# A fused four-layer transformer on one core: the first two layers by halves, and the last feed-forward's ternary weights made in the second layer

## What was changed

The two barriers in the front are gone, and the first two cross parts and the first feed-forward pass on each half as soon as it is done. The product-key statistics are read out of PSUM, ScalarE's Gelu moves into the pipeline over the tiles, and tile 0's maxima stand ahead of the reciprocal lengths. The moments, normalisation and transposes of the attention's first half, and the keys of its first two tiles, are made during the last steps of the first feed-forward; GpSimd does the product of a tile's step before the mask of the next. The ternary weights' absolute values, sums and thresholds are made on ScalarE, TensorE and GpSimd at the head of the product-key feed-forward, their comparisons on VectorE in its last steps, and the rest on GpSimd during the attention; they leave the third layer's experts. In the last layer the order of products and copies of the two branches is changed, and four of the six idle products are gone. The last group of weights is loaded ahead of the others.

```diff
...
-        LAYERS = (0, 1, 2)
+        LAYERS = (0,)
...
+        def half_rstd_pool(g, n, j):
+            half = slice(4 * j, 4 * j + 4)
+            g.wait_ge(var_ready, 2 * n + j + 1)
+            g.tensor_scalar(shifted[:, half], MV[:, half, 1], EPS, None, ALU.add).then_inc(own_pool, 1)
+            g.wait_ge(own_pool, 2 * n + j + 2)
+            g.tensor_tensor(rstd[:, half], shifted[:, half], minus_half[:, 0:4], ALU.pow).then_inc(std_ready, 1)
...
+        def half_moments_vector(v, o, j):
+            for t in range(4 * j, 4 * j + 4):
+                o.mark(v.bn_stats(STATS[:, t, :], x_tile(t)))
+            o.settle()
+            for t in range(4 * j, 4 * j + 4):
+                ins = v.bn_aggr(MV[:, t, :], STATS[:, t, :])
+            ins.then_inc(var_ready, 1)
+
+        def half_scaled_vector(v, n, j):
+            v.wait_ge(std_ready, 2 * n + j + 1)
+            for t in range(4 * j, 4 * j + 4):
+                v.tensor_scalar(h_tile(t), x_tile(t), MV[:, t, 0:1], rstd[:, t:t + 1], ALU.subtract, ALU.mult)\
...
         def l0x_vector(v, o):
             v.wait_ge(in_x, 16)
-            norm_vector(v, o, x_tile, h_tile, 0, meanwhile=lambda: context_mean_vector(v, o))
+            for j in range(2):
+                half_moments_vector(v, o, j)
+            context_mean_vector(v, o)
+            for j in range(2):
+                half_scaled_vector(v, 0, j)
             v.wait_ge(gate_ready, 1)
             for j in range(2):
                 v.wait_ge(l0_out, j + 1)
-                add_to_x(v, 0, j, bank[2 + j][:, :])
+                o.link(add_to_x(v, 0, j, bank[2 + j][:, :]))
+                half_moments_vector(v, o, j)
+                if j == 0:
+                    v.wait_ge(in_pack[1], 16)
+                    v.tensor_tensor(keysq, W("pk_keys"), W("pk_keys"), ALU.mult).then_inc(pk_keys, 1)
...
+            for j in range(2):
+                context_rows_tensor(pe, j)
+                half_turn_tensor(pe, 0, j)
+                if j == 1:
+                    l0x_half_tensor(pe, 0)
+            l0x_half_tensor(pe, 1)
...
+        def weights_abs_scalar(a):
+            a.wait_ge(in_pack[3], 16)
+            a.activation(wabs, weff, ACT.Abs).then_inc(b_kept, 1)
+            a.activation(pabs, peff, ACT.Abs).then_inc(b_kept, 1)
+
+        def weights_sums_tensor(pe):
+            pe.wait_ge(pk_qa, 4)
+            pe.wait_ge(b_kept, 2)
+            pe.matmul(bank[6][:, :], W("ones"), wabs, start=True, stop=True).then_inc(b_sum, 1)
+            for c in range(CHUNKS):
+                ins = pe.matmul(bank[7][:, 0:P], W("ones"), pabs[:, P * c:P * c + P], start=(c == 0), stop=(c == 3))
+            ins.then_inc(b_sum, 1)
+            pe.matmul(bank[5][0:RANK, :], W("b_fb", rows=RANK), W("b_ut", rows=RANK), start=True, stop=True)\
+                .then_inc(b_sum, 1)
...
+        def weights_fast_tensor(pe):
+            pe.wait_ge(b_kept, 5)
+            pe.matmul(bank[7][:, :], W("b_v", rows=RANK), t1, start=True, stop=True).then_inc(b_sum, 1)
+
+        def weights_sums_scalar(a):
+            a.wait_ge(b_sum, 1)
+            a.copy(wsum, bank[6][:, :]).then_inc(b_kept, 1)
+            a.wait_ge(b_sum, 2)
+            a.copy(psum, bank[7][:, 0:P]).then_inc(b_kept, 1)
...
+        def scale_pool(g, scale, minus, plus, n, done):
+            g.tensor_scalar(scale, scale, 1.0 / n, 1e-5, ALU.mult, ALU.max).then_inc(b_pool, 1)
+            g.wait_ge(b_pool, done + 1)
+            g.tensor_scalar(minus, scale, -0.5, None, ALU.mult).then_inc(b_pool, 1)
+            g.tensor_scalar(plus, scale, 0.5, None, ALU.mult).then_inc(b_pool, 1)
+
+        def scales_pool(g):
+            g.wait_ge(b_kept, 3)
+            scale_pool(g, wsum, whalf, wplus, P, 0)
+            g.wait_ge(b_kept, 4)
+            scale_pool(g, psum, phalf, pplus, HIDDEN, 3)
+
+        def signs_vector(v, first):
+            if first:
+                v.wait_ge(b_pool, 3)
+                v.tensor_tensor(wneg, weff, whalf, ALU.is_lt).then_inc(b_signs, 1)
+                v.wait_ge(b_signs, 1)
+                v.tensor_tensor(weff, weff, wplus, ALU.is_gt).then_inc(b_signs, 1)
+            else:
+                v.wait_ge(b_pool, 6)
+                v.tensor_tensor(by_chunk(pneg), by_chunk(peff), over_chunks(phalf), ALU.is_lt).then_inc(b_signs, 1)
+                v.wait_ge(b_signs, 3)
+                v.tensor_tensor(by_chunk(peff), by_chunk(peff), over_chunks(pplus), ALU.is_gt).then_inc(b_signs, 1)
+
+        def weights_pool(g, i):
+            if i == 1:
+                g.wait_ge(b_kept, 6)
+                g.tensor_scalar(fast, fast, W("b_gate"), None, ALU.mult).then_inc(b_pool, 1)
+            elif i == 2:
+                g.wait_ge(b_signs, 2)
+                g.tensor_tensor(weff, weff, wneg, ALU.subtract).then_inc(b_pool, 1)
+            elif i == 3:
+                g.wait_ge(b_pool, 8)
+                g.tensor_tensor(weff, weff, wsum, ALU.mult).then_inc(b_pool, 1)
+            elif i == 4:
+                g.wait_ge(b_signs, 4)
+                g.tensor_tensor(peff, peff, pneg, ALU.subtract).then_inc(b_pool, 1)
+            elif i == 5:
+                g.wait_ge(b_pool, 10)
+                g.tensor_tensor(by_chunk(peff), by_chunk(peff), over_chunks(psum), ALU.mult).then_inc(b_pool, 1)
+            elif i == 7:
+                g.wait_ge(b_pool, 11)
+                g.tensor_tensor(weff, weff, fast, ALU.add).then_inc(b_w, 1)
...
         def l0f_vector(v, o):
-            norm_vector(v, o, x_tile, h_tile, 1, meanwhile=lambda: l0f_ahead_vector(v, o))
+            for j in range(2):
+                half_scaled_vector(v, 1, j)
             l0f_keys_vector(v, o)
+            l0f_ahead_vector(v, o)
+            l0f_spread_keys_vector(v, o)
...
+            for j in range(2):
+                for a_ in range(2):
+                    v.wait_ge(pk_q, 2 * j + a_ + 1)
+                    v.bn_stats(st[:, 2 * a_ + j, :], bank[4 + 2 * a_ + j][:, :]).then_inc(pk_moments, 1)
...
-            l0f_spread_keys_vector(v, o)
+            for j in range(2):
+                here = slice(HALF * j, HALF * j + HALF)
+                for a_ in range(2):
+                    v.wait_ge(pk_qa, 2 * j + a_ + 1)
+                    v.tensor_scalar(qn[:, a_, here], qa[:, a_, here], scale, shift, ALU.mult, ALU.add)\
+                        .then_inc(pk_qn, 1)
+            v.wait_ge(pk_qn, 4)
+            v.tensor_tensor(sq[:, 1, HALF:2 * HALF], qn[:, 1, HALF:2 * HALF], qn[:, 1, HALF:2 * HALF], ALU.mult)\
+                .then_inc(pk_last_sq, 1)
 
             v.wait_ge(pk_norm2, 1)
-            v.tensor_scalar(n2, bank[3][:, :], 1e-24, None, ALU.max).then_inc(pk_n2, 1)
+            for j in range(2):
+                here = slice(HALF // 2 * j, HALF // 2 * (j + 1))
+                v.tensor_scalar(n2[:, here], bank[3][:, here], 1e-24, None, ALU.max).then_inc(pk_n2, 1)
+            largest_vector(v, o, 0)
...
-                    v.wait_ge(pk_score, t + 1)
-                    for g_ in range(PK_GROUPS):
-                        o.mark(v.max(top[:, g_, :], raw[:, g_, :]))
+                    if t >= 1:
+                        largest_vector(v, o, t)
...
+                if step == TILES:
+                    next_stats_vector(v, o, 0, range(4))
+                    signs_vector(v, True)
+                elif step == TILES + 1:
+                    next_shift_vector(v, 0)
+                    next_stats_vector(v, o, 1, (4, 5))
+                    signs_vector(v, False)
+                elif step == TILES + 2:
+                    next_stats_vector(v, o, 1, (6,))
+                elif step == TILES + 3:
+                    next_stats_vector(v, o, 1, (7,))
...
+        def next_normalise_scalar(a, j):
+            a.wait_ge(c1_shift, j + 1)
+            for t in range(4 * j, 4 * j + 4):
+                a.activation(h_tile(t), x_tile(t), ACT.Identity, bias=nshift[:, t:t + 1], scale=rstd[:, t:t + 1])\
+                    .then_inc(normed, 1)
...
+        def next_turn_tensor(pe, j):
+            for t in range(4 * j, 4 * j + 4):
+                pe.wait_ge(normed, 2 * TILES + t + 1)
+                ins = pe.transpose(bank[4][:, P * (t % 4):P * (t % 4) + P], h_tile(t), ident)
+            ins.then_inc(turned, 1)
...
+        def keys_ahead_tensor(pe):
+            pe.wait_ge(in_pack[2], REST)
+            pe.wait_ge(pk_mask, TILES)
+            pe.wait_ge(pk_chosen, TILES)
+            for i in range(AHEAD):
+                pe.matmul(bank[5 + i][:, 0:P], W("a1_k"), CT[:, P * i:P * i + P], start=True, stop=True)\
+                    .then_inc(a_keys, 1)
...
         def l0f_tensor(pe):
+            pe.wait_ge(in_pack[1], 16)
+            for j in range(2):
+                half_turn_tensor(pe, 1, j)
             pe.wait_ge(pk_keys, 1)
             pe.matmul(bank[2][:, 0:2 * P], W("ones"), keysq, start=True, stop=True).then_inc(pk_keysum, 1)
...
-
-            for a_ in range(2):
-                pe.wait_ge(pk_sq, a_ + 1)
+            weights_sums_tensor(pe)
```

(226 more changed lines are left out.)

190 lines of the change are left out of this document (64 added, 126 removed).

## The program it belongs to

```python
x = x + tanh(g_xattn[0]) * L0_xattn(layernorm(x), ctx)      # x @ W1.T + mean(ctx) @ W2.T + b
x = x + tanh(g_ffn[0])   * L0_ffn(layernorm(x))             # product keys, top 4 of 32 twice, 8 heads
x = x + tanh(g_xattn[1]) * L1_xattn(layernorm(x), ctx, ctx) # 16 heads, position bias, mask
x = x + tanh(g_ffn[1])   * L1_ffn(layernorm(x))             # 8 attention experts, top 2
x = x + tanh(g_xattn[2]) * L2_xattn(layernorm(x), ctx)
x = x + tanh(g_ffn[2])   * L2_ffn(layernorm(x))             # 16 experts, top 4, and a shared one
x = x + tanh(g_xattn[3]) * L3_xattn(ctx, layernorm(x))      # latent attention, 2 heads
x = x + tanh(g_ffn[3])   * L3_ffn(layernorm(x))

def L0_ffn(h):
    q = batch_norm(h @ Wq + bq)              # moments over all tokens and heads
    s0, s1 = l2norm(q[:16]) @ l2norm(k0).T, l2norm(q[16:]) @ l2norm(k1).T
    ...                                      # top 4 of each, softmax over the 16 pairs
    return sum(up[idx] * gelu(down[idx] @ h) * w)

def L3_ffn(x):
    def bitlinear(x, w):
        scale = max(mean(abs(w), axis=1), 1e-5)
        return x @ (clip(round(w / scale), -1, 1) * scale).T
    h = bitlinear(x, w_fc) + gate * (x @ v.T @ fast_b.T @ u.T)
    return bitlinear(relu(h) ** 2, w_proj)
```

## Baseline

| what | value |
|---|---|
| time, median of 3 runs | 506.18 us (504.37 to 506.93) |
| the profiled execution, its time and its span | 504.67 us, 502.9 us |
| granted TensorE clock, mean | 0.929 |
| busy: TensorE, VectorE, ScalarE, GpSimd | 412.5, 366.8, 217.2, 178.2 us |
| first cross part and first feed-forward | 0 to 88.2 us of the span |
| 20:60 us, busy TensorE and VectorE, granted clock | 20.7 and 28.5 of 40 us, 0.66 to 0.81 |
| 380:440 us (experts of the third layer), busy TensorE and VectorE, granted clock | 57.5 and 45.4 of 60 us, 1.00 |
| 450:470 us (last layer), busy TensorE and VectorE, granted clock | 15.6 and 10.4 of 20 us, 0.70 and 0.83 |

### Its profile

One profiled execution on the slowest core, in us unless ns is written; L12 is line 12 of the kernel. 1 busy time (PEld: TensorE's weight loads), 2 busy tenths in 40 slices (PEclk: granted clock), 3 DMA queues, 4 the chain that ended last, 5 costly groups with the idle time before them and its releaser, 6 DMA issues. The chain is left out here.

```text
span 502.9 us, 11112 instructions
## 1 busy us (share of the span) xinstructions
PE 412.5 (82%) x4322; PEld 275.9 (55%) x4322; DVE 366.8 (73%) x1107; ACT 217.2 (43%) x483; POOL 178.2 (35%) x181
## 2 busy tenths in 40 slices
PE   3575597779979778979999877879879999987986
PEld 1433575446656435757666665546545556664654
DVE  5656895369985579778888699779977868666443
ACT  0173862245544256445564343155535324534512
POOL 4200645334311426935957755656011100001010
PEclk9876799779988899989999799989999999988899
DMA  8800000000000000000000000000100000000000
GB/s 326 366 0 0 3 0 2 1 1 1 4 1 1 1 1 1 3 1 4 1 3 3 1 2 4 0 1 11 36 1 0 2 0 1 1 2 0 1 21 22
DMA packets 5064, 10.45 MB, mean 21 GB/s; under 512 B 530, under 2 KB 3730, under 8 KB 4628
## 3 DMA queue, kind: packets, MB, share of 16 engines
q1 hardware_dynamic: 5012, 9.74, 5.1%
HBM read 9.21 MB, written 0.52 MB: 19 GB/s over the span
## 5 line engine op out<-in xcount | busy, mean ns | idle before, releaser
L1169 PE MATMUL bank<-HT,pack 128*128 128x256 f32 x128 | 41.1, 434 | 10.3 <-ACT KBD L1182 8.2
L1218 POOL TENSOR_TENSOR scratch<-scratch,probs 128x512 f32<-128x512 f32 x28 | 35.3, 1270 | 15.8 <-ACT scratch L1191 15.8
L1169 PEld LDWEIGHTS bank<-HT,pack 128*128 128x128 f32 x128 | 21.7, 203 | 20.0 <-ACT KBD L1182 13.2
L778 ACT ACTIVATE probs<-probs 128x512 f32<-128x512 f32 x32 | 20.2, 631 | 25.8 <-DVE probs L814 25.8
L1288 DVE TENSOR_TENSOR probsT<-bank,probs 128x512 f32<-128x512 f32 x32 | 20.5, 682 | 11.1 <-PE bank L1385 11.1
L1649 POOL TENSOR_SCALAR var_eps<-mean_var 128x4 f32<-128x4 f32 x6 | 1.4, 228 | 72.4 <-DVE mean_var L1639 72.4
L535 PE MATMUL bank<-pack,scratch 128*128 128x128 f32 x128 | 19.6, 301 | 8.3 <-POOL scratch L598 8.3
L1452 POOL TENSOR_TENSOR KT<-KT,KBD 128x512 f32<-128x512 f32 x16 | 16.7, 1043 | 27.0 <-DVE KBD L1277 26.7
L1261 DVE TENSOR_REDUCE rowmax<-bank 128x8 f32<-128x512 f32 x32 | 21.8, 680 | 6.0 <-PE bank L1339 5.8
L1428 ACT COPY probsT<-bank 128x512 f32<-128x512 f32 x32 | 18.7, 585 | 14.4 <-PE bank L1365 14.3
L810 DVE TENSOR_REDUCE rowmax<-bank 128x8 f32<-128x512 f32 x32 | 22.0, 687 | 3.4 <-PE bank L650 2.9
(11 more groups left out here) (363 smaller groups left out, 1108.1 us busy)
## 6 DMA issues: line engine op xcount, KB each, us to landing
pack<-in_pack SPq DMA_DIRECT2D x1, 2048.0 KB, 10.6
pack<-in_pack SPq DMA_DIRECT2D x1, 1736.0 KB, 15.1
pack<-in_pack SPq DMA_DIRECT2D x1, 1163.5 KB, 17.4
pack<-in_pack SPq DMA_DIRECT2D x1, 576.5 KB, 5.0
X<-in_x SPq DMA_DIRECT2D x1, 512.0 KB, 4.1
ctxT<-in_ctxt SPq DMA_DIRECT2D x1, 512.0 KB
pack<-in_pack SPq DMA_DIRECT2D x1, 512.0 KB, 11.4
QT<-in_ctx SPq DMA_DIRECT2D x1, 512.0 KB
```

The costliest lines, as they stand in the source:

```text
L778: a.activation(PB[:, at:at + HALF], PB[:, at:at + HALF], ACT.Exp).then_inc(a_exp, 1)
L1169: ins = pe.matmul(out[:, 0:2 * P], W("e_k" if kind == "K" else "e_q", P * i, P), HT[:, 2 * P * q:2 * P * q + 2 * P], start=True, stop=True)
L1218: g.tensor_tensor(qx[:, q % 2, i].rearrange("p b (s k) -> p b s k", s=2), qs[q_count(n) % 2].rearrange("p (b k) -> p b k", b=4)[:, :, None ...
```

## Forecast, written ahead of the run

The prediction took latency to bound the front and end, and TensorE the third layer's experts; 5 + 9 + 3 + 5 = 22 us off 506.2 gave 484 us, range 475 to 492 us.

## Timing with the edit

New time over old: 0.9531, so faster.

The changed kernel took 485.56 us as the median of 4 runs (479.31 to 487.03), against 505.38 us for the kernel before (504.37 to 506.93). The ratio is 0.9531, with a 95% interval of 0.9434 to 0.9628: faster by 3.7 to 5.7%. This ratio leaves out the two executions of 486.81 and 487.03 us, which lie more than 1.5% above the fastest; the two medians alone would give 0.961. The profiled execution took 479.31 us and its span is 477.5 us, 25.4 us less than the 502.9 us before. It was the fastest of the four, with a mean granted clock of 0.939; the others had 0.915 to 0.924.

A forecast was written before the change was run, and what follows sets the result against it.

The forecast's parts named there:

- the front: Start of the kernel to the last product-key update of X: earlier starts less about 3 us of new costs, net 5 us saved.
- the seam: Last product-key update of X to first attention scores: about 3 of 12.2 us should stay, 9 us saved.
- the experts: Third layer's experts, bound by TensorE: about 3 us of sums leave TensorE, 3 us saved.
- the end: Last layer: earlier second-half transposes give 4 to 5 us and the new order 1 us more, put at 5 us.
- the second half's transposed input: Front: ready at 27.5 us before, forecast to come at about 21.5 us.
- Tile 0's 1.67 us of maxima: Product keys in the front: these maxima were forecast to fill a wait of 1.64 us.
- 2 us for Gelu inside the pipeline: Front: Gelu and its table loads inside the pipeline were forecast to cost about 2 us.
- VectorE's four comparisons: Seam: comparisons of about 0.7 us for the ternary weights, forecast to fall into VectorE's waits.
- VectorE's 8.5 us: Third layer's experts: 8.5 us of work taken from VectorE, forecast as mostly no saving because TensorE is the bound.
- the second latent half's earlier transposes: Last layer: transposes waited until 455.9 us though their input was ready at 450.4 us; 4 to 5 us saved.
- the new order of the two branches: Last layer: forecast to give 1 us beyond the transposes' saving.
- The forecast's way to slower: Third layer's experts: TensorE's clock at 0.70 for 60 us costs 25 us, ending at about 509 us; slower at 0.02.

## Review

### Why the prediction was right, and where it was not

**The main cause.** The kernel got faster because chains that ran one behind the other now overlap, at the seam to the first attention and in the last layer. From the last update of X in the product keys to the first attention scores 12.5 us passed before and 3.2 us after (85.61 to 88.80 us). With the seam put back in series in the changed kernel the first scores came 8.5 us later, counted from the first update of X, and the kernel took 492.3 us, a ratio of 0.975 to the kernel before instead of 0.953. Between the two latent updates of X 33.5 us passed before and 24.9 us after; with the old order put back it was 34.0 us, and the kernel took 492.8 us (ratio 0.975). The early ternary weights, for all their code, are worth nearly nothing: with them back in the experts the kernel took 482.7 us (ratio 0.956, 0.952 to 0.960), against 485.6 us (ratio 0.953, 0.943 to 0.963) with them early. What is left is the front, where the halves, the missing barriers, the statistics out of PSUM and the order of the maxima all changed at once. No run puts one of them back, so how its lead of some 6 us divides among them is not shown.

**The total.** Forecast were 484 us and a gain of 22 us; the median was 485.56 us. The profiled span fell by 25.4 us, the medians by 19.8 us. Term by term, in the profiled executions: the front was put at 5 us and gave 2.2 at the last update of the product keys; the seam was put at 9 and gave 9.3; the experts were put at 3 and gave 4.2; the end was put at 5 and gave 8.6. The stretch from the first attention's scores to the end of the second attention gave 0.9 us that weren't forecast. So errors of opposite sign met in the total, and that it came so close is in part luck.

**The front: the lead was there, and most of it was lost again.** The forecast had the first update of X some 3 us sooner and the second half's transposed input at 21.5 us. They were 2.2 us and 23.7 us: 3.8 us ahead of the 27.5 us before, not 6. The rest of the front did better: the maxima of tile 2 stood 6.1 us ahead (46.28 against 52.42 us). Tile 0's 1.67 us of maxima do run, all but some 0.8 us, in the wait for the lengths: they started at 38.89 us, the lengths came at 39.66 us, and the reciprocal started at 40.47 us. From tile 0's maxima to tile 2's 7.4 us passed instead of 6.2, since the reciprocal (0.94 us) and its copy (0.29 us) now stand between them. The forecast's 2 us for Gelu inside the pipeline left no lasting loss. TensorE's score products of tile 3 waited 6.08 us, until it was done, where they had waited 3.41 us before, and tile 3's maxima stood 5.1 us ahead (51.22 against 56.35 us), but tile 4's stood 6.4 us ahead again (55.38 against 61.74 us). The lead was still 6.3 us at the sixth update of X and 2.2 us at the eighth:

```profile
84.66 0.35 DVE L465 SCALAR_TENSOR_TENSOR X<-bank,gate,X 128x128 f32<-128x128 f32 x1
```

```profile
78.36 0.34 DVE L647 SCALAR_TENSOR_TENSOR X<-bank,gate,X 128x128 f32<-128x128 f32 x1
```

**The seam: the size was right, the step beside it was wrong.** The forecast was that about 3 us would stay of the 12.2 us from the end of the last update of X to the first scores. 2.8 us stayed (85.96 to 88.80 us). But it also said that VectorE's four comparisons "of about 0.7 us fall into its waits". They did not: without them, the changed kernel reached its first scores 3.8 us sooner (85.00 against 88.80 us, and 4.1 us sooner counted from the first update of X). They took 5.3 us instead of 2.8, and they stand in VectorE's order ahead of the last two tiles' products with Gelu. They are one part of the lost lead: without them the last update came 2.8 us sooner, counted from the first. The other part is the overlap itself: with the moments and the scaling of the seam put back behind the last update, and the comparisons still in place, it came 4.6 us sooner. The timeline of the changed kernel shows why the comparisons were so long:

```profile
76.07 1.45 DVE L407 TENSOR_TENSOR scratch<-pack,scratch 128x512 f32<-128x512 f32 x1
...
77.55 0.69 DVE L409 TENSOR_TENSOR pack<-pack,scratch 128x512 f32<-128x512 f32 x1
...
79.12 3.77 POOL L1091 TENSOR_TENSOR scratch<-KT,pack 128x1024 f32<-128x1024 f32 x2
79.17 1.86 DVE L604 SCALAR_TENSOR_TENSOR rsum<-mean_var,rstd 128x4 f32<-128x4 f32 x1 [0.47 <-POOL rstd L197]
...
81.36 2.08 DVE L412 TENSOR_TENSOR scratch<-pack,scratch 128x512 f32<-128x512 f32 x1
...
82.87 2.00 POOL L419 TENSOR_SCALAR scratch<-scratch,pack 128x512 f32<-128x512 f32 x1
...
83.46 1.06 DVE L414 TENSOR_TENSOR pack<-pack,scratch 128x512 f32<-128x512 f32 x1
84.45 0.28 DVE L574 TENSOR_TENSOR scratch<-bank,scratch 128x128 f32<-128x128 f32 x1
```

An instruction on 128 x 4 elements (L604) took 1.86 us while GpSimd spread the first tile's keys, and ended when that spread did, at 81.0 us. The same instruction took 0.16 us in the kernel with the seam in series, where GpSimd wasn't spreading keys. The comparison that started inside the second spread took 2.08 us. The last product with Gelu (L574) came right behind the last comparison, and TensorE was idle for 1.5 us until then.

The Trainium skill, "SBUF — State Buffer", section "SBUF: two separate sides", says that VectorE and GpSimd share one pair of ports which is held for a whole instruction, so that the other waits, and that a VectorE instruction with two inputs in SBUF needs it against a GpSimd instruction that reads SBUF. The traces agree: L604 reads two SBUF tensors, and stood 1.86 us beside a spread and 0.16 us without one.

**The experts: right in kind.** TensorE was put at 3 us of work less, and VectorE's 8.5 us at nearly nothing, since TensorE is the bound there. The first half, where the weights had been made, took 34.5 us instead of 38.7, with 4.7 us less of TensorE's work, and it was 38.7 us again when the weights were put back. The second half took 34.6 us in both, though VectorE did 2.7 us less there, which bears out that VectorE isn't the bound. So the term is 4.2 us.

**The end: the mis-sized term.** The forecast gave 4 to 5 us for the second latent half's earlier transposes, and 1 us for the new order of the two branches. The first was right: with that step alone put back the distance between the latent updates was 29.1 us instead of 24.9, so it is 4.2 us. The second was 4.9 us (34.0 less 29.1). Before the change TensorE did the last feed-forward's first products ahead of the latent scores, and the latent chain waited behind them: the first products ran in one block of 4.02 us from 468.81 us, ScalarE had copied the latent keys and queries by 470.0 us, and the scores started at 472.8 us. After the change the block is cut into pieces between the latent steps: the copies were done at 448.9 us and the scores started at 449.5 us. TensorE's rows before, then after:

```profile
468.81 4.02 PE L2079 MATMUL bank<-HT,pack 128*128 128x512 f32 x8
472.76 0.39 PE L1896 MATMUL bank<-KT,VM 2*128 2x512 bf16 x1
```

```profile
447.66 1.91 PE L2238 MATMUL bank<-HT,pack 128*128 128x512 f32 x2
449.50 0.60 PE L2117 MATMUL bank<-KT,VM 2*128 2x512 bf16 x1
...
452.50 1.98 PE L2238 MATMUL bank<-HT,pack 128*128 128x512 f32 x4
...
455.32 1.02 PE L2238 MATMUL bank<-HT,pack 128*128 128x512 f32 x2
```

This was to be seen in the trace before, and the forecast didn't look.

**The other side.** The forecast's way to slower was a lower clock in the third layer's experts. The granted clock in that stretch was 1.00 before and stayed there (360:429 us after: 1.00). It didn't happen. The clock shows elsewhere, in the first attention:

```profile
88.80:154.56 65.76, 58.16 (x695) 38.21 (x694) 51.14 (x114) 32.91 (x83) 21.96 (x20) 0.92 0.01 2
```

```profile
86.70:150.06 63.36, 55.54 (x695) 36.91 (x694) 51.24 (x115) 32.98 (x83) 15.85 (x15) 0.96 0.01 2
```

```profile
89.83:160.16 70.33, 63.47 (x695) 41.88 (x694) 51.52 (x114) 33.05 (x83) 21.99 (x20) 0.83 0.01 2
```

These are the stretches from the first scores to the last update of X of the attention, in the changed kernel, in the one with the ternary weights back in the experts, and in the one with the old end (columns: stretch, length, then busy us and instructions of TensorE, its weight loads, VectorE, ScalarE, GpSimd; then the granted clock, DMA share and GB/s). The first and the third run the same 695 products in this stretch and differ in nothing there, yet one took 65.8 us at a granted clock of 0.92 and the other 70.3 us at 0.83. Those 4.6 us are no part of any change, and single spans must be compared with this in mind.

The 2.4 us between the first and the second aren't GpSimd's passes on the weights. The last pass ended at 128.2 us, and from the first scores to the seventh of the eight updates of X the two kernels took 57.6 and 57.7 us. The difference lies behind it, between the seventh and the last update, where GpSimd did the same in both and the granted clock was 0.79 in the changed kernel and 1.00 in the other:

```profile
146.41:154.56 8.15, 7.74 (x33) 5.19 (x31) 1.58 (x6) 5.13 (x12) 0.69 (x2) 0.79 0.00 0
```

```profile
144.42:150.06 5.64, 5.10 (x28) 3.71 (x26) 1.58 (x7) 4.01 (x10) 0.70 (x2) 1.00 0.00 0
```

So the forecast that GpSimd's passes fit between its key spreads held.

### What to carry to other kernels

At a seam between two layers, take the moments, the scaling and the transposes of the half that is done during the last steps of the other, and make whatever doesn't depend on the result ahead: 12.5 us became 3.2 here, though the steps made ahead held the last update up by 4.6 us. Work that is moved "into an engine's waits" must be checked in that engine's order: if a product that the next stage waits for stands behind it, it is on the path. Beside a GpSimd instruction it may also take two to three times as long as alone (2.08 against 0.7 us here). Where two independent chains share TensorE, look in the trace for blocks of one chain that the other waits behind, and cut them: that gave 4.9 us here, as much as letting the transposes start earlier (4.2 us).

### What the runs showed of the hardware that was not expected

A VectorE instruction of 0.16 us took 1.86 us while GpSimd worked on 1,024 columns beside it, in all five kernels with the two side by side. It showed already at the start of the kernel before, where VectorE's eight scalings took 3.93 us beside a 2.33 us memset of GpSimd; with the memset moved ahead they took 2.14 us (0.27 us each), as each did in the second norm before.

The idle products meant to keep TensorE busy cost most where the clock was low: two of them (four records) took 3.62 us in 443:448 us of the kernel with the old end, at a granted clock of 0.52, and the transposes that the latent chain needed stood behind them. The two that the changed kernel still has took 1.88 us at a granted clock of 1.00 (462:465 us).
